# Another merge order of three threads on every engine of a four-layer graph network

## What was changed

The five strings of `MERGE` are others. Each has as many L, T and B as before, so every engine executes the same operations, and each thread's own operations keep their order. The new strings were chosen with the durations of operations that a trace of the kernel showed.

```diff
--- before.py
+++ after.py
@@ -27,15 +27,15 @@
 
 
 MERGE = {
-    "pe": "TLLTBTBTTLLTTTTTTTBTTBTTLLTTBTLTTLTTLBTTTLLLTTBTLBTLTTLTBLTTTTBLLTTTLTBBLTBBTTBLTTTBLTTTBTLTTBTLTBBT"
-          "LTLLBLTTTTTTTTLLTTLTLTTTBBBTBTTTLBTTBTTBLBTTTTTTTTT",
-    "act": "LLTBTTBTBTTTTTTLLLTBBTTTBBTLTLTTTLBTTLBBTBBTBLTBTLLTTLTTLLLTLTLTLLTTTTTBBTLLTBLBLTTBTTTBLLTTTTBTLTBT"
-           "LTBBTTTBBTBTTTTBLLTBBTTTBBLTLTTBBTBTTBTLTTTTLTTTTTTTTT",
-    "dve": "BBBBTTTBBTBTTLTTLLTLTLTTTBTTLLLLLTLLBTLLTTLLTBLTLTBTBBTLBTLBTBTLBTBBLTTTTLTBBLBTBBTBLBLBLTBTBBBLLTBB"
-           "LTLBTLTBTTTTTTBTTLTBBLLTTTTBTLTBTBLBLLLLLBLTLTLTTTLTLLLTBBTLLBBBTTBBTTLBTTBBTLBTTTTTLBTBBTBBTBBTBLBB"
-           "TBTBTBTBBBBTTTT",
-    "pool": "TLTLLLTLLLLLLLLBLLLLLLLTTBLBBBTBTBBBTBTT",
-    "sp": "TTTLLBTTLTBLBTLLTTLLLBBTTBTBTTBLTLLLB",
+    "pe": "LLTBBLTTBTBTLBTTTLTBTTLTTBLBTTTLTTBTTLTBTLLTTTLTTTTLBBTTLTTLTBBTTBLBTBTTBTTBBTLBTLTTTTLLTTTTLLTTLTLT"
+          "TTTLLTTLTTTBLTBBTTTBTTTTBLTTLBTBLLTTTBTLLTTTTTTTTTT",
+    "act": "LLBBTBTBBTLLBTBBLBTTTBTBBBTBLTTLTTTTTLLTTTLTTTTLTLTTTTTBBLLTLTLLBTBLBBTTLBTTLBTBBTTTBTTBTLBTLBBTLTLT"
+           "TLTLTBLTLTBTTBTTTTTTTBTBBTTBTTTTTLLTLLTTTTLTLTTTTTTTTT",
+    "dve": "LBBBBLLBBTTBLBTBTLTBLTLBLTBTBBLLLLTBLTBTLBTTBTBTLTLBBBLLTBTTBTTBBBLTLTBTBTTBBTTBTBLTLTTBTLTBTBBTBLTT"
+           "TBBBBTLTTBTLLTBLLTBLLTTLTBBTLTTTLTTLBTLTLTBLLBTLTTLTTBTTLTLLBLBTTBTLTLLLTBTTBLTLBTBBBBTLTBTLTBBTBBBL"
+           "TBTTLTBTBBTTTTT",
+    "pool": "TLTLBLLTLLLLLLLLTLBLLBLLLLTBBTBBBLBTBTTT",
+    "sp": "LTTLTLTTBLLBBLTLBLTTLTTBTBTBTTBTLLLLB",
 }
```

## The program it belongs to

```python
x = _layernorm(x + _L0_gnn_ref(x, adj, ...))   # hypergraph convolution, twice:  D^-1 H B^-1 H^T (x W^T), H = (adj != 0)
x = _layernorm(x + _L1_gnn_ref(x, adj, adj, ...))   # 8 heads: softmax(q k^T * scale * 2 adj) v, then Wo
x = _layernorm(x + _L2_gnn_ref(x, adj, ...))   # relu([x, adj x / deg] W^T)
x = _layernorm(x + _L3_gnn_ref(x, adj, ...))   # transition = adj * exp(leaky_relu(..)) / row sum; three powers of it mixed
```

## Where the time went without the edit

| | before |
|---|---|
| median of 3 runs | 2446.26 us (2434.99 to 2450.96) |
| profiled execution, its own time | 2447.69 us |
| its span | 2445.9 us |
| PE busy | 1966.0 us (80%) |
| DVE busy | 1576.9 us (64%) |
| ACT busy | 1326.7 us (54%) |
| POOL busy | 674.0 us (28%) |
| mean granted clock of PE | 0.877 |
| chain that ended last | PE 63%, issue 16%, DVE 7%, POOL 5%, ACT 5%, DMA 3% |

### Profiler output for the unedited kernel

The page is one execution under the profiler, slowest core; times in us unless marked ns, Lnnn a source line. Parts: engine busy times, 40 slices in busy tenths (PEclk is TensorE's granted clock), DMA queues, the critical chain, the costliest instruction groups (busy, mean ns, idle before and its releaser), DMA issues.

```text
span 2445.9 us, 51091 instructions
## 1 busy us (share of the span) xinstructions
PE 1966.0 (80%) x15552; PEld 1713.0 (70%) x15552; DVE 1576.9 (64%) x4975; ACT 1326.7 (54%) x3084; POOL 674.0 (28%) x666
## 2 busy tenths in 40 slices
PE   3768897969979796997969698797969879697774
PEld 2656686858768685876868587686858768586664
DVE  4335575767757575774757678575757758576654
ACT  2135564646646464664646466464646656464642
POOL 1213231323223132322313232232324223132011
PEclk8669898989989897998989799898979989898977
DMA  4040515132141514214151411415141141513100
GB/s 121 0 133 18 140 37 155 37 105 75 51 118 43 148 37 124 58 48 118 45 147 37 125 55 51 118 49 144 37 134 54 51 109 49 143 37 104 47 27 26
DMA packets 180081, 192.72 MB, mean 79 GB/s; under 512 B 16368, under 2 KB 117616, under 8 KB 179824
## 3 DMA queue, kind: packets, MB, share of 16 engines
q1 hardware_dynamic: 179824, 189.33, 27.2%
HBM read 130.56 MB, written 58.72 MB: 77 GB/s over the span
## 4 chain that ended last, share of the span: by engine, by line
PE 63%; issue 16%; DVE 7%; POOL 5%; ACT 5%; DMA 3%; SPq 1%; DVEq 0%; POOLq 0%; ACTq 0%
PE bank L825 11%; PE bank L813 11%; PE bank L814 10%; PE bank L815 10%; PE bank L967 4%; PE bank L946 3%; POOL squares L1257 2%; PE bank L839 2%; ACT probs L1139 1%; PE bank L898 1%; PE bank L899 1%; PE bank L840 1%; PE bank L859 1%; PE bank L849 1%; PE bank L860 1%
## 5 line engine op out<-in xcount | busy, mean ns | idle before, releaser
L1444 DVE CUSTOM_DVE_ANT_0 probs<-bank,mask 128x512 f32<-128x512 f32 x512 | 351.3, 686 | 213.6 <-PE bank L946 187.1
L1150 ACT ACTIVATE probs_t<-bank 128x512 f32<-128x512 f32 x512 | 305.2, 596 | 240.6 <-PE bank L825 232.7
L825 PE MATMUL bank<-ident,probs 128*128 128x128 f32 x2048 | 330.8, 286 | 99.3 <-ACT probs_t L1150 99.3
L1139 ACT ACTIVATE probs<-probs,neg_top 128x512 f32<-128x512 f32 x512 | 369.3, 721 | 67.2 <-DVE neg_top L1449 65.2
L825 PEld LDWEIGHTS bank<-ident,probs 128*128 128x128 f32 x2048 | 239.5, 146 | 169.2 <-issue 87.3
L946 PE MATMUL bank<-k_pack,q_pack 96*128 96x512 f32 x512 | 244.9, 478 | 12.5 <-issue 9.4
L1228 POOL TENSOR_TENSOR cx_lo<-cx_tmp,cx_hi 128x128 fp32r<-128x128 f32 x128 | 66.2, 517 | 558.6 <-ACT cx_hi L1169 558.6
L1066 ACT ACTIVATE adjt_raw<-bank 128x512 f32<-128x512 f32 x64 | 36.2, 591 | 264.6 <-PE bank L825 264.6
L1294 POOL TENSOR_TENSOR adjt_whole<-adjt_whole,e_big 128x512 f32<-128x512 f32 x64 | 93.3, 1459 | 281.3 <-DVE e_big L1569 281.3
L813 PE MATMUL bank<-y_hi,adjt_hi 128*128 128x258 f32 x512 | 150.5, 294 | 14.6 <-DVE adjt_lo L1315 13.1
L967 PE MATMUL bank<-probs_t,values 128*32 128x128 f32 x4096 | 145.7, 285 | 20.1 <-ACT recip_t L1160 20.1
(11 more groups left out here) (250 smaller groups left out, 6291.0 us busy)
## 6 DMA issues: line engine op xcount, KB each, us to landing
qk_kept<-qk_out SPq DMA_DIRECT2D x64, 512.0 KB, 2.8
adjt_whole<-adjt_kept SPq DMA_DIRECT2D x128, 256.0 KB, 3.0
k_pack<-qk_kept SPq DMA_DIRECT2D x48, 512.0 KB, 7.4
q_pack<-qk_kept SPq DMA_DIRECT2D x384, 64.0 KB, 2.5
adj_raw<-in_adj_dram SPq DMA_DIRECT2D x64, 256.0 KB, 9.2
adjt_kept<-adjt_raw SPq DMA_DIRECT2D x64, 256.0 KB, 2.4
mask<-in_adj_dram SPq DMA_DIRECT2D x64, 256.0 KB, 6.1
x_in<-in_x_dram SPq DMA_DIRECT2D x16, 512.0 KB, 5.4
```

What stands on the lines that cost most here:

```text
L825: last = pe.transpose(bank[:, c(s)], tiles[s], ident[:])
L1139: act.activation(probs[:, i % P_RING, :], probs[:, i % P_RING, :], ACT.Exp, bias=neg_top[:, i:i + 1], scale=SCALE2, accum_out=sums[:, i:i ...
L1150: act.activation(probs_t[:, i % PT_RING, :, :], ring_t.bank(f"t{i}")[:].rearrange("p (s q) -> p s q", s=NT), copy).then_inc(pt_ready.sem, 1)
L1444: dve.tensor_tensor_reduce(probs[:, i % P_RING, :], ring_s.bank(f"s{i}")[:], mask[:, row % M_RING, :], 1.0, -3.4e38, ALU.mult, ALU.max, to ...
```

## Measured

The edit saved 4.1% of the run time.

The changed kernel takes 2345.94 us (median of 4 runs, 2343.18 to 2350.02) against 2448.61 us (4 runs, 2434.99 to 2453.43). The ratio is 0.9591, with a 95% interval of 0.9549 to 0.9633: 4.1% faster, some 100 us. The profiled execution took 2347.44 us, with a span of 2345.6 us.

A forecast was written before the change was run, and what follows sets the result against it. TensorE was taken to bound the steady rounds; 3.3 us less idle time and 0.5 us of clock gave 3.5 to 4 us a round, some 50 us off 2446, taken as 2400 us, range 2325 to 2470.

The forecast's parts named there:

- I count nothing for the start.: Start of a loop pass, some 13 us of TensorE idle time (about 8 and 5 us): no gain counted.
- A third of 10 us goes: Waits at probs transposes, context output and squares chain, 10 us or so a round: a third goes, 3.3 us.
- The clock, 0.5 us of products a round: Products behind TensorE's stops run at a slower clock; less idle time wins back 0.5 us a round.
- The strongest way to the other side: Pass start: values products, then x2 transposes, queue behind a late load; 4 us more a pass, about 2500 us; slower 0.21.
- The number of rounds: Gain of 3.5 to 4 us a round, counted over 13 passes and two rounds beside them: some 50 us.

## Review

### Why the prediction was right in its direction and wrong in its size

The prediction said 2400 us, 50 us less, from shorter waits in the middle of a pass and nothing from its start. The kernel came to 2345.9 us, about 100 us less. The direction held, and the range of 2325 to 2470 held the time, but the sum was half of what came. The step that failed is the start of a loop pass, which was put at nothing: the idle time of TensorE there fell by 3.3 us a pass, some 39 us of the 100. The shorter waits in the middle, on which the forecast rested, gave 1.5 us a pass where it had counted 3.3.

**The main cause.** The new orders removed 5.9 us of each 142.2 us pass of the loop: 4.8 us of idle time of TensorE and 1.1 us of busy time. The largest single part is 3.3 us of idle time at the start of a pass, 13.1 us before and 9.8 after. It stands there as two stops, one in front of the first product and one six products later, and nearly all that was won is in the second: 5.1 us before and 2.1 us after, for 8.0 and 7.7 us of the first. By all that the traces show these are stops for instructions. The second stop always stands behind exactly six products of a pass, in all nine kernels traced, whether those are six values products or a turn and a half of adj_raw; in the changed kernel it stands inside a group of four transposes, where nothing waits for a semaphore. TensorE resumed from it 2.5 to 2.8 us (the means of the nine kernels) after a 16 KB packet of the instruction queue had started, with a standard deviation under 0.2 us in each. In the one pass that the loop is entered by no branch back is taken. There the first product of the kernel before starts 0.5 us behind the round before, for 8.0 us in the passes behind a branch; and with the new order of the loads alone, which has the first adj load landed by then, its seventh product starts there after 1.9 us, with neither stop, for 13.8 us behind a branch. The Trainium skill (Runtime: NRT & Kernel Launch, section Instruction fetch mechanics) states that a taken branch outside the pages held forces a DMA fetch before execution goes on, and that blocks have 16 KiB; these traces agree. It also says that the cost of crossing a block boundary is mostly hidden; right behind the branch it was not, with 5.1 us before and 2.1 us after, and the measurement decides.

**What sets their length.** Data loads do. With the orders of the kernel before kept and only k_pack and mask loads cut, the two stops went from 13.1 to 5.4 us a pass and the kernel from 2444 to 2330 us, with TensorE's waits in front of its transposes of probs unchanged (99.4 us for 99.3). In the kernel before, SP issues the loads of the next pass late, because they stand behind the output store in its stream, and the store waits for the last norm of thread B, the thread of the last two layers. These two fences are SP's timeline around the end of a pass, of the kernel before (a pass that ends at 1104.5 us) and of the changed one (1196.2 us); L728 keeps q and k, L796 is the output store, L741 loads k_pack, L705 adj_raw.

```profile
1083.34 11.62 SPq L728 DMA_DIRECT2D qk_kept<-qk_out  x3
1100.77 0.37 SPq L796 DMA_DIRECT2D out_dram<-y  x1
1102.10 1.39 SPq L741 DMA_DIRECT2D k_pack<-qk_kept  x3
1103.82 1.49 SPq L705 DMA_DIRECT2D adj_raw<-in_adj_dram  x2
...
1112.42 0.35 SPq L705 DMA_DIRECT2D adj_raw<-in_adj_dram  x1
```

```profile
1179.15 8.14 SPq L728 DMA_DIRECT2D qk_kept<-qk_out  x4
1188.69 0.37 SPq L796 DMA_DIRECT2D out_dram<-y  x1
1189.78 0.37 SPq L705 DMA_DIRECT2D adj_raw<-in_adj_dram  x1
1190.73 0.85 SPq L741 DMA_DIRECT2D k_pack<-qk_kept  x2
1191.83 0.36 SPq L705 DMA_DIRECT2D adj_raw<-in_adj_dram  x1
...
1196.94 0.35 SPq L705 DMA_DIRECT2D adj_raw<-in_adj_dram  x1
```

The store leaves 3.7 us ahead of the end of that pass before, and 7.5 us ahead after; the fourth adj load is issued 8 us behind the end before and 1 us behind it after. So more of the traffic is over when the instructions are needed. The next fences are 10 us from 4 us behind the end of the pass on (busy times, granted clock, share of the DMA engines, GB/s), first before and then after:

```profile
core 0: us, PE busy (x) PEld busy (x) DVE busy (x) ACT busy (x) POOL busy (x), PEclk, DMA share, GB/s
1108.50:1118.50 10.00, 1.64 (x6) 1.35 (x6) 1.38 (x4) 0.00 (x0) 2.34 (x1) 0.50 1.09 266
```

```profile
1200.20:1210.20 10.00, 4.86 (x22) 4.50 (x23) 4.49 (x8) 1.62 (x3) 2.37 (x1) 0.50 0.44 128
```

The DMA engines moved 266 GB/s there before and 128 GB/s after; TensorE did 6 products and 22. That B's finish is what moved the loads was tested by putting its last norm, 1.7 us of VectorE, back to its old place in the changed kernel: the store slipped by 2.7 us, the second stop went from 2.1 back to 4.1 us, the idle time at the start grew from 9.8 to 11.4 us, and the kernel took 2363.8 us instead of 2345.9. That is half of the 3.3 us. The first stop doesn't fit so simple an account: in that kernel it fell from 7.7 to 5.7 us, while a wait of 1.7 us for adj itself appeared behind it. The order among the loads is not it: the old order of the first loads in the changed kernel took 2338.5 us, and SP's new string in the kernel before 2473.2 us, which is 1.2% slower than before.

Point by point:

- **"I count nothing for the start."** This is the term that failed: TensorE's "issue" waits in front of the values products and the adj transposes fell by 38.5 us over the span, from 159.2 to 120.7. The prediction took the second stop for a wait on the adj load. The row said "issue", that the profile shows nothing waited for, and in the kernel before the first two adj loads had landed 3.5 to 7.7 us before TensorE went on. The 8 us it took for a constant. The new orders indeed left 7.7 of them, but with fewer load bytes 3.6 were left. SP's loads in those very microseconds were named and given no part in it.
- **"A third of 10 us goes", 3.3 us a pass in the middle.** Too high as a net sum, and too low for the waits that it named. The waits in front of the turns of probs (TensorE's transposes of the attention's probabilities) fell by 4.0 us a pass, from 4.6 to 0.6, but the new order brought 3.1 us of waits for dn_rep and for the z products. Outside the start the idle time of a pass fell by 1.5 us and not by 3.3. Part of how the turns are filled was tested: with four products of thread B, those of its first hop, put behind turn 23 and no longer between the turns, a pass was 1.35 us longer and the kernel took 2367.6 us.
- **The clock, 0.5 us of products a round.** Too small. For the same products TensorE's busy time fell by 1.1 us in a pass, from 118.7 to 117.6, and by 25.9 us over the span, about half of it in the twelve passes. The rows showed the sign (1.09 us for a turn of four blocks at a granted clock of 0.50, 0.59 us elsewhere). The time at the slower clock was 28.9 us of a pass before and 22.7 us after.
- **The strongest way to the other side**, a late adj load that the values products queue behind, 4 us more a pass. It didn't come. With the values product put first again the kernel took 2371.5 us, 1.1% more: the old head of TensorE's string was the worse one in the new surroundings.
- **The number of rounds.** The prediction multiplied by 15, 13 passes and two rounds beside them, at 3.5 to 4 us each. Twelve passes gained 5.9 us each, and the kernel was 7 us ahead by the end of the first round with attention and gained 8 and 9 us in the next two, although no branch back stands in front of these three.

What stays open: of the 5.9 us a pass, putting the last norm back alone returned 1.7 us, all of it at the start, and putting the first hop's products back alone returned 1.4 us. The other half of the 3.3 us at the start and the rest of the pass weren't isolated, and the 29 us outside the twelve passes weren't tested. How the stops depend on the traffic in detail is open too: the kernel with fewer bytes and the one with the late norm both moved 1.9 MB of data between 4 and 14 us behind the end of a pass, and stopped for 5.4 and 9.8 us (11.4 us with the wait for adj_raw). The kernel before with SP's new string moved 2.1 MB there, for 2.7 MB before, and its second stop was 5.5 us, for 5.1.

### What to carry to other kernels

A stop called "issue" at the head of a loop pass isn't a constant: look at what the DMA queues carry at that moment, and at which wait in the issuing engine's stream holds the next pass's loads back. Here the output store held them, and it waited for the third thread's last norm: with this norm late in the changed kernel, TensorE's second stop was 4.1 us, with it early 2.1 us. Look also whether data that TensorE seems to wait for had landed by then; here it had. Orders are chosen jointly; one engine's new string among the old ones (SP's, +1.2%) can lose what the set gains.

### What the runs showed of the hardware

- Behind the branch back of a hardware loop TensorE stood 8.0 us, and again 5.1 us after six products, with 266 GB/s moved by the DMA engines in 10 us of one pass that reach from the first stop into the second. With fewer load bytes the same two stops took 3.6 and 1.8 us.
- TensorE resumed 2.5 to 2.8 us (second stop) and 2.8 to 3.8 us (first stop) behind the start of a 16 KB packet of the instruction queue. What the data loads stretch is the time until that packet starts: 4.7 and 12.0 us behind the end of a pass before, 4.6 and 8.8 us in the changed kernel, and 0.4 and 4.4 us in the kernel before with fewer load bytes.
- VectorE stood at the head of a pass too: 7.8 us as a mean of 12 passes, in front of a norm, in the kernel before, and 3.5 us there with fewer load bytes.
